# Attention's normalised input by features: a transposed load and GpSimd in place of TensorE transposes

**Trace summary.** How to read it: one execution, slowest core, us unless ns; L and a number is a source line. 1 busy time by engine, 2 the same in 40 slices (tenths; PEclk the granted TensorE clock), 3 DMA queues, 4 the chain that set the end, 5 groups by cost and what they waited for, 6 DMA issues and landing times. The chain is left out here.

```text
span 3516.4 us, 87586 instructions
## 1 busy us (share of the span) xinstructions
PE 3425.4 (97%) x28948; PEld 2924.2 (83%) x28948; DVE 2773.5 (79%) x6123; ACT 2617.6 (74%) x4556; POOL 1693.9 (48%) x1450
## 2 busy tenths in 40 slices
PE   5999999999999999999999999986999999999999
PEld 4888888888888888888888888865888888888888
DVE  6788888888888888888888888856777777777776
ACT  3778788888888887888888887875767666676765
POOL 1566666666666666666666665662121211212122
PEclk9999999999999999999999999988999999999999
DMA  4444444454544444444545444431121211111120
GB/s 134 128 122 140 124 134 135 122 147 115 146 123 140 125 136 129 128 141 118 150 116 145 121 142 124 128 103 63 61 72 48 72 51 69 66 53 72 48 72 37
DMA packets 412463, 377.95 MB, mean 107 GB/s; under 512 B 31857, under 2 KB 326897, under 8 KB 412402
## 3 DMA queue, kind: packets, MB, share of 16 engines
q1 hardware_dynamic: 412402, 377.16, 36.1%
HBM read 242.30 MB, written 134.22 MB: 107 GB/s over the span
## 5 line engine op out<-in xcount | busy, mean ns | idle before, releaser
L434 POOL TENSOR_TENSOR probs_lo<-probs,probs_hi 128x512 f16<-128x512 f32 x1024 | 1218.3, 1193 | 820.4 <-ACT probs L495 820.2
L488 ACT ACTIVATE probs_hi<-bank,exp_scale 128x512 f16<-128x512 f32 x1024 | 704.0, 687 | 288.9 <-PE bank L913 279.6
L495 ACT ACTIVATE probs<-bank,exp_scale 128x512 f32<-128x512 f32 x1024 | 706.2, 690 | 0.7 <-POOL probs_lo L434 0.7
L811 DVE TENSOR_REDUCE row_max<-bank 128x2 f32<-128x512 f32 x1024 | 667.5, 683 | 11.7 <-PE bank L954 9.4
L1308 POOL TENSOR_TENSOR tanh_r<-tanh_r,y_sb 128x512 f32<-128x512 f32 x128 | 174.2, 1392 | 817.5 <-DVE tanh_r L1533 817.5
L954 PE MATMUL bank<-k_stack,q_stack 96*128 96x256 f16 x2048 | 397.0, 275 | 6.8 <-DVE row_max L811 5.9
L913 PE MATMUL bank<-q_stack,k_stack 97*128 97x256 f16 x2048 | 394.6, 274 | 1.5 <-ACT probs L495 1.5
L935 PE MATMUL bank<-v_sb,probs_hi 128*128 128x65 f16 x2048 | 321.6, 197 | 12.3 <-POOL probs_lo L434 4.9
L984 PE MATMUL bank<-ctx_hi,wk_hi 128*128 128x256 f32 x1024 | 312.8, 305 | 17.2 <-DVE ctx_lo L719 15.4
L984 PE MATMUL bank<-xn_hi,wq_hi 128*128 128x256 f32 x1024 | 310.6, 303 | 0.1
L938 PE MATMUL bank<-v_sb,probs_hi 128*128 128x65 f16 x2048 | 310.0, 191 | 0.0
(11 more groups left out here) (177 smaller groups left out, 10827.4 us busy)
## 6 DMA issues: line engine op xcount, KB each, us to landing
k_stack<-parts_dram SPq DMA_DIRECT2D x384, 128.0 KB, 2.9
q_stack<-parts_dram SPq DMA_DIRECT2D x384, 128.0 KB, 2.9
ctx_raw<-in_ctx_t SPq DMA_DIRECT2D x64, 512.0 KB, 4.6
x_sb<-in_x SPq DMA_DIRECT2D x128, 256.0 KB, 3.3
parts_dram<-parts_k SPq DMA_DIRECT2D x128, 256.0 KB, 3.0
parts_dram<-parts_q SPq DMA_DIRECT2D x128, 256.0 KB, 2.5
res<-in_x SPq DMA_DIRECT2D x128, 256.0 KB, 2.8
x_dram<-res SPq DMA_DIRECT2D x128, 256.0 KB, 3.0
```

Of the source, the lines that this page charges most:

```text
L434: nc.gpsimd.tensor_tensor(probs_lo[u % HALVES][:, :, :], probs[u % 2][:, :, :], probs_hi[u % HALVES][:, :, :], ALU.subtract).then_inc(prob ...
L488: nc.scalar.activation(probs_hi[u % HALVES][:, :, :].rearrange("p a t -> p (a t)"), st_bank[u % 2][:, :], ACT.Exp, scale=exp_scale[:, n % ...
L495: nc.scalar.activation(probs[u % 2][:, :, :].rearrange("p a t -> p (a t)"), st_bank[u % 2][:, :], ACT.Exp, scale=exp_scale[:, n % 2:n % 2 ...
L811: nc.vector.tensor_reduce(row_max[:, u, :], s_bank[u % 2][:, :].rearrange("p (j t) -> p j t", j=T), AX.X, ALU.max).then_inc(max_ready, 1)
```

**Starting point.**

| | us |
|---|---|
| time, median of 3 (lowest to highest) | 3518.22 (3517.92 to 3519.23) |
| the profiled execution's own time | 3518.19 |
| its span in the profile | 3516.4 |
| PE busy (TensorE matmuls) | 3425.4, 97% |
| DVE busy (VectorE) | 2773.5, 79% |
| ACT busy (ScalarE) | 2617.6, 74% |
| POOL busy (GpSimd) | 1693.9, 48% |
| landing of a 512 KB load of `ctx_raw` | 4.6 |
| landing of a 256 KB load of `x_sb` | 3.3 |

**Computes.**

```python
def _layernorm(x, axis=-1, eps=1e-05):
    m = jnp.mean(x, axis=axis, keepdims=True)
    v = jnp.var(x, axis=axis, keepdims=True)
    return (x - m) / jnp.sqrt(v + eps)

# attention: Q from _layernorm(x), K and V from ctx_1024
Q = query @ Wq.T + bq
K = key @ Wk.T + bk
V = value @ Wv.T + bv
energy = jnp.einsum('bhqd,bhkd->bhqk', Q, K) / scale
attn = jax.nn.softmax(energy, axis=-1)
x = jnp.einsum('bhqk,bhkd->bhqd', attn, V)
return x @ Wo.T + bo
# whole kernel
x = x + jnp.tanh(g_xattn[0]) * _L0_xattn_ref(_layernorm(x, axis=-1), ctx_1024, ctx_1024, ...)
x = x + jnp.tanh(g_ffn[0]) * _L0_ffn_ref(_layernorm(x, axis=-1), ...)
```

**Modification.** x is also passed in transposed and loaded with features on partitions (`xt`, two buffers). Mean and variance still come from the token-major x, ten slots earlier, and in the same step the scale (`rstd`) and shift (`centre`) are written to DRAM and read back as rows spread to all partitions (`norm_rows`). GpSimd multiplies each of four 128x256 chunks of `xt` by the scale row and adds the shift row, in eight slots. ScalarE and VectorE make `xn_hi` and `xn_lo` from `xt` in SBUF; ScalarE's normalising pass and TensorE's transposes are gone.

```diff
+        SCALE_SLOTS = (8, 9, 11, 12)
+        SHIFT_SLOTS = (13, 15, 0, 1)
...
+            def load_input(b, n):
+                if n >= 1:
+                    sp.wait_ge(ln_step, 2 * T * (b - 1) + T)
+                for j in range(T):
+                    sp.dma_start(x_sb[j][:, :], x[b, j * P:(j + 1) * P, :]).then_inc(x_in[j], DMA_INC)
+                if n >= 2:
+                    sp.wait_ge(xt_lo, 2 * (b - 1))
+                sp.dma_start(xt[n % 2][:, :, :], x_t[b, :, :].rearrange("(c p) t -> p c t", p=P))\
+                    .then_inc(xt_in[n % 2], DMA_INC)
+
+            def spread_norm(b, n):
+                if n == B - 1:
+                    sp.wait_ge(xt_lo, 2 * (B - 1))
+                sp.wait_ge(centre_ready, b + 1)
+                for i in range(2):
+                    for j in range(T):
+                        sp.dma_start(norm_dram[i, j * P:(j + 1) * P].rearrange("(p o) -> p o", o=1),
+                                     norm[:, i, j:j + 1]).then_inc(norm_saved, DMA_INC)
+                sp.wait_ge(norm_saved, 4 * DMA_INC * (b + 1))
+                for i in range(2):
+                    sp.dma_start(norm_rows[:, i, :], norm_dram[i:i + 1, :].to_broadcast([P, S]))\
+                        .then_inc(norm_in, DMA_INC)
...
                     stack_k_upper(s - 1, n - 1, has(n - 4))
                     stack_q(s - 1, n - 1, 1)
-                if has(n + 1):
-                    for j in range(T):
-                        if n >= 0:
-                            sp.wait_ge(xt_psum, 2 * s + j + 1)
-                        sp.dma_start(x_sb[j][:, :], x[s + 1, j * P:(j + 1) * P, :]).then_inc(x_in[j], DMA_INC)
                 if n == -1:
+                    load_input(0, 0)
                     load_weights()
                     load_context(1, 1)
                 if has(n):
                     save(s, n, 0, 0, parts_k, k_lo_ready, k_saved)
                     save(s, n, 1, 0, parts_k, k_lo_ready, k_saved)
+                if has(n + 2):
+                    load_input(s + 2, n + 2)
+                if has(n + 1):
+                    spread_norm(s + 1, n + 1)
...
+            def scale_input(b, n, c):
+                if c == 0:
+                    pool.wait_ge(norm_in, 2 * DMA_INC * (b + 1))
+                    pool.wait_ge(xt_in[n % 2], loaded(b, n))
+                part = xt[n % 2][:, c, :]
+                nc.gpsimd.tensor_tensor(part, part, norm_rows[:, 0, :], ALU.mult).then_inc(xt_scaled, 1)
+
+            def shift_input(b, n, c):
+                pool.wait_ge(xt_scaled, C * b + c + 1)
+                part = xt[n % 2][:, c, :]
+                nc.gpsimd.tensor_tensor(part, part, norm_rows[:, 1, :], ALU.add).then_inc(xt_ready, 1)
...
-                    if k == 13 and has(n + 1):
+                    if k == 3 and has(n + 1):
...
                     if has(n - 2):
                         probs_rest(s - 2, n - 2, k)
+                    if k in SCALE_SLOTS and has(n + 1):
+                        scale_input(s + 1, n + 1, SCALE_SLOTS.index(k))
+                    if k in SHIFT_SLOTS[:2] and has(n + 1):
+                        shift_input(s + 1, n + 1, SHIFT_SLOTS.index(k))
+                    if k in SHIFT_SLOTS[2:] and has(n):
+                        shift_input(s, n, SHIFT_SLOTS.index(k))
...
             def transposed_hi(b, n, j):
-                act.wait_ge(xt_psum, 2 * b + j + 1)
+                act.wait_ge(xt_ready, C * b + 2 * j + 2)
                 if n > 0:
                     act.wait_ge(q_psum, 2 * b)
-                nc.scalar.activation(xn_hi[:, :, j * P:(j + 1) * P], acc[1 - j][:, :].rearrange("p (c t) -> p c t", c=C),
-                                     ACT.Copy).then_inc(xt_hi, 1)
+                cs = slice(2 * j, 2 * j + 2)
+                nc.scalar.activation(xn_hi[:, cs, :], xt[n % 2][:, cs, :], ACT.Copy).then_inc(xt_hi, 1)
...
-                    if k == 15 and has(n + 1):
-                        normalised(s + 1)
...
-            def transposed_lo(b, j):
+            def transposed_lo(b, n, j):
                 dve.wait_ge(xt_hi, 2 * b + j + 1)
-                at = slice(j * P, (j + 1) * P)
-                nc.vector.tensor_tensor(xn_lo[:, :, at], acc[1 - j][:, :].rearrange("p (c t) -> p c t", c=C),
-                                        xn_hi[:, :, at].bitcast(F32), ALU.subtract).then_inc(xt_lo, 1)
+                cs = slice(2 * j, 2 * j + 2)
+                nc.vector.tensor_tensor(xn_lo[:, cs, :], xt[n % 2][:, cs, :], xn_hi[:, cs, :].bitcast(F32),
+                                        ALU.subtract).then_inc(xt_lo, 1)
...
+                    if k == 1 and has(n + 1):
+                        statistics(s + 1, n + 1)
+                    if k == 2 and has(n + 1):
                         dve.wait_ge(ln_step, 2 * T * (s + 1) + T)
-                        if n >= 0:
-                            dve.wait_ge(xn_ready, 2 * (s + 1))
...
-                    if k == 11 and has(n + 1):
-                        statistics(s + 1, n + 1)
-                    if k == 12 and has(n + 1):
+                    if k == 2 and has(n + 1):
                         variance(s + 1)
-                    if k == 15 and has(n + 1):
-                        layer_norm(s + 1)
+                    if k == (7 if n == -1 else 4) and has(n + 1):
+                        layer_norm(s + 1, n + 1)
...
-                    else:
-                        pe.wait_ge(xt_lo, 2 * s + 1)
+                    elif has(n - 4):
+                        pe.wait_ge(x1_ready, 2 * (s - 4) + 2)
+                    elif n >= 1:
+                        pe.wait_ge(q_lo_ready, 2 * s)
                 last = transposed_product("k", ctx_hi[n % 2], ctx_lo[n % 2], pair, acc[pair], half)
...
-                            pe.wait_ge(xt_lo, 2 * s + 2)
+                            pe.wait_ge(k_lo_ready, 2 * s + 1)
...
-                    if k in (1, 3) and has(n):
-                        transpose_x(s, n, k // 2)
```

More of the change, by code:

```diff
@@ L32, with attention_pass @@
 I32 = mybir.dt.int32
-def attention_pass(nc, psum, early, eye_sb, minus_half, mix_weights, x, ctx_t, g, wq_t, bq, wk_t, bk, wv_t, bv,
-                   wo_t, bo, eye, parts_dram, x1):
+def attention_pass(nc, psum, early, eye_sb, minus_half, mix_weights, x, x_t, ctx_t, g, wq_t, bq, wk_t, bk, wv_t, bv,
+                   wo_t, bo, eye, parts_dram, norm_dram, x1):
     B, S, D = x.shape
@@ L111, in attention_pass @@
         eps = sb("eps_a", [P, T], F32)
-        rstd = sb("rstd_a", [P, T], F32)
-        centre = sb("centre_a", [P, T], F32)
+        norm = sb("norm_a", [P, 2, T], F32)
+        rstd, centre = norm[:, 0, :], norm[:, 1, :]
         ctx_raw = [sb(f"ctx_raw{i}", [P, C, S], F32) for i in range(2)]
@@ L146, in attention_pass @@
         res = [sb(f"res{j}", [P, D], F32) for j in range(T)]
+        xt = [sb(f"xt{i}", [P, C, S], F32) for i in range(2)]
+        norm_rows = sb("norm_rows", [P, 2, S], F32)
         ones_row = o_rest[0][0:1, 0, :, :].rearrange("p h d -> p (h d)")
@@ L178, in attention_pass @@
         centre_ready = sem("centre_ready")
-        xn_ready = sem("xn_ready")
-        xt_psum = sem("xt_psum")
+        xt_in = [sem(f"xt_in{i}") for i in range(2)]
+        norm_saved = sem("norm_saved")
+        norm_in = sem("norm_in")
+        xt_scaled = sem("xt_scaled")
+        xt_ready = sem("xt_ready")
         xt_hi = sem("xt_hi")
@@ L446, in step @@
                     pool.wait_ge(w_lo_ready["q"], 1)
+                    pool.wait_ge(xt_scaled, C)
+                    pool.wait_ge(xt_ready, 2)
                     for i, stack in enumerate(k_stack):
@@ L458, in step @@
                         pool.wait_ge(var_ready, s + 2)
-                        nc.gpsimd.tensor_tensor(rstd[:, :], var_eps[:, :], minus_half[:, 0:T], ALU.pow)\
-                            .then_inc(rstd_ready, 1)
+                        if n >= 0:
+                            pool.wait_ge(norm_saved, 4 * DMA_INC * (s + 1))
+                        nc.gpsimd.tensor_tensor(rstd, var_eps[:, :], minus_half[:, 0:T], ALU.pow).then_inc(rstd_ready, 1)
                     if has(n - 2):
                         probs_rest(s - 2, n - 2, k)
+                    if k in SCALE_SLOTS and has(n + 1):
[4 more added lines that the diff above has]
+                        shift_input(s, n, SHIFT_SLOTS.index(k))
                 if n == B + 1:
@@ L537, in context_hi @@
                 nc.scalar.activation(ctx_hi[n % 2][:, cs, :], raw, ACT.Copy, scale=scale).then_inc(ctx_hi_ready, 1)
[L539 to L543, removed]
             def output_hi(b, n, j):
@@ L823, in variance, with layer_norm @@
                     nc.vector.bn_aggr(mean_var[:, j, :], stats[:, j, :]).then_inc(ln_step, 1)
-            def layer_norm(b):
+            def layer_norm(b, n):
                 dve.wait_ge(rstd_ready, b + 1)
-                nc.vector.scalar_tensor_tensor(out=centre[:, :], in0=mean_var[:, :, 0], scalar=-1.0, in1=rstd[:, :],
+                if n >= 1:
```

(15 more changed lines are left out.)

**After the run.** The kernel now needs 13.1% more time.

| | before | changed |
|---|---|---|
| time, median, us | 3518.48 | 3981.9 |
| lowest to highest, us | 3517.92 to 3519.23 | 3972.25 to 3982.64 |
| span of the profiled execution, us | 3516.4 | 3980.8 |
| POOL busy, us | 1693.9 | 2071.9 |

The changed kernel takes 1.1311 times as long (95% interval 1.1297 to 1.1325): 463 us more, 7.2 us for each of the 64 items. The forecast was 3472 us.

The account below looks back on a forecast made before the run. TensorE was taken to bound the attention pass: 56 us saved by dropped transposes, minus 6 us for a later start, gives 50 us less, minus a little for late buffers: 3472 us, range 3440 to 3525.

Parts of the forecast that it names:

- TensorE bounds the attention pass, and without the 2 x 4 transposes it saves 0.88 us an item, 56 us.: Attention pass: TensorE busy 1399.61 of 1400.00 us; two groups of four input transposes at 0.44 us removed, 64 items, 56 us.
- A later start: Start of the kernel: the first item was to start about 6 us later, taken off the 56 us gained.
- The round trip queues behind 1.5 MB but arrives nearly in time, since there are 12 us.: Scale and shift through DRAM, behind about 1.5 MB: nearly in time, some 12 us between key projections and GpSimd's first multiplication.
- The way to the other side: Round trip 3 us late in GpSimd's in-order queue, TensorE losing 1.5 us an item, 96 us: 3564 us; chance of slower 0.22.
- GpSimd runs about 1 us late, and the buffers hide it.: GpSimd before its subtractions: about 1 us late from added operations, hidden by two buffers of probs and a three-head lag.
- The share of time: GpSimd's busy share: from 64% to 78%, with eight 128x256 operations of 0.64 us, about 5.1 us an item, added.
- The move of the variance steps frees a little on GpSimd.: GpSimd before its subtractions, idle 1.00 to 2.13 us there: variance steps moved to an earlier slot free a little more.

**Why the prediction was wrong.**

**Main cause.** The changed kernel takes 463 us more, and about 355 us are lost because scale and shift are written to DRAM as 512 separate packets of 4 bytes an item. SyncE waits 7.9 us for these writes before it can issue the read-back and the residual loads behind it. GpSimd, which works in order, waits for the rows that are read back (468.7 us in the whole run). The low parts of the probabilities behind this wait come late, and TensorE runs dry: of its 189 idle us from 600 to 2000 us, 125.1 are waits for them. With the same 2 KB written in 64 packets of 32 bytes instead (constants, from 16 partitions; every wait and all else kept), SyncE's wait fell to 3.0 us and the time from 3981.9 to 3622.5 us. Whether the number of packets, their size or the number of partitions weighs, no run separates.

The parts below are differences between kernels, each measured against the kernel before: the changed kernel was 13.11% slower, with 32-byte packets 3.03%, without the round trip 2.83%, with GpSimd's eight operations cut to 16 columns as well 1.13%, and with the statistics also moved one slot earlier it was 1.00% faster. 1% is 35.2 us; taken off in another order, the shares might differ.

| part | measured, us |
|---|---|
| 4-byte packets (13.11 - 3.03%) | +355 |
| the rest of the round trip (3.03 - 2.83%; the intervals overlap) | +7 |
| GpSimd's eight operations, 256 columns against 16 (2.83 - 1.13%) | +60 |
| statistics in VectorE's slot 1 (1.13 + 1.00%) | +75 |
| all else, transposes and normalising pass left out included | -35 |

Point by point:

- *TensorE bounds the attention pass, and without the 2 x 4 transposes it saves 0.88 us an item, 56 us.* The bound was right: each later loss came in as idle time of TensorE or as its lower clock. The gain exists, and its size was about right: with the round trip gone, GpSimd's operations cut to 16 columns and the statistics moved, the kernel took 3482.64 us, 0.9900 of before. From 600 to 2000 us TensorE was busy 34.9 us an item there and 35.9 before (39.6 and 39.0 items in 1400 us), 1.0 us less. But it is still idle for 18 of the 1400 us, 0.46 us an item or about 29 us in all, which leaves about the 35 us. A later start was right in kind for the changed kernel: the first input copy came at 37.7 us instead of 29.2.
- *The round trip queues behind 1.5 MB but arrives nearly in time, since there are 12 us.* This is the step that failed. The trip was priced by bytes in a queue, and the bytes ahead did not matter: in one traced item the DMA engines moved nothing from 1031 to 1036.4 us, and SyncE still waited for the writes. With the writes issued ahead of the x loads it still waited 7.3 us an item (4013.66 us). The trip took 15.9 us in that item, from the first write at 1026.57 us to GpSimd's first multiplication at 1042.46, and GpSimd was free for it at 1035.19, 8.6 us after that write and not some 12. What mattered was the form of the writes, and it could have been read from the diff: one element from each of 128 partitions, four times. By the Trainium skill's "DMA: Bandwidth & Descriptors", section "Rules for kernel authors", a non-contiguous last dimension becomes one descriptor per element. The trace agrees: the packets under 512 bytes rose from 31857 to 71793, of which 64 x 512 = 32768 are these writes, one for each element. The same page of the Trainium skill, section "Specifications", adds that transfers under 512 bytes fall short of line rate. The 32-byte packets are below that too, and with them SyncE's wait was still only 3.0 us.
- *The way to the other side: rows 3 us late, 1.5 us an item, 96 us.* The mechanism was named and given too little: GpSimd waited 7.28 us in one traced item, and the kernel lost 7.2 us an item. But the wait for the rows was only the first to show. With GpSimd not waiting for the rows at all the kernel still took 3866.39 us, and with the multiplications three to four slots later 4006.13 us, because the residual loads stand behind the same wait of SyncE and GpSimd then waited for them (135.8 and 141.2 us from 600 to 2000 us). The forecast looked at one consumer of the trip, not at what else the waiting queue holds back.
- *GpSimd runs about 1 us late, and the buffers hide it.* Wrong. The share of time was right as an average where no trip stops GpSimd (77% from 600 to 2000 us in the kernel without it, 78% forecast), though one multiplication took 0.88 us on average and not 0.64. But the work sits in slots 8 to 1 of the next step, and from slot 9 on GpSimd then has no pause. ScalarE's input copy waits for its last additions, VectorE's low part behind that copy takes up to 1001 ns instead of 695, and the row maxima that TensorE needs come later. Cutting the eight operations to 16 columns, in the kernel without the round trip, brought TensorE's waits for these maxima from 61.3 to 36.6 us (600 to 2000 us) and gave back 60 us.
- *The move of the variance steps frees a little on GpSimd.* What the two statistics cost on VectorE, moved from its slot 11 to slot 1, was put at nothing. Their 1.28 us stood ahead of the row maxima, just behind a copy that VectorE already waits 2.95 us for. One slot earlier, in that wait, they let TensorE's waits for the row maxima fall from 36.6 to 17.5 us (600 to 2000 us), and the time fell from 3556.45 to 3482.64 us.
- *Not in the forecast: the clock.* An idle TensorE came back at half its clock: after 3 us without work the granted clock was 0.50 and 0.53 for the next 6 us, then 1.00 again. The Trainium skill's "TensorE: Matmul & The Clock Gate", Part 1, has the array fall to 1.2 GHz when idle; the trace agrees with its 0.50. From 600 to 2000 us the mean granted clock was 0.94, about 84 us of full speed beside the 189 us of idle time, so by this estimate the clock makes some three tenths of what TensorE lost there. No run measured it by itself.

**What to carry to other kernels.**

Count packets and look at their size, not only bytes: a column with one element on each of 128 partitions makes 128 packets, and 512 of them cost 7.9 us of waiting where 64 packets with the same bytes cost 3.0. When a queue that issues in order is made to wait for a transfer, list everything behind the wait and who needs it; taking away one consumer's wait only shows the next one. An operation moved on an engine off the bound is a change of its own: price it by what stands behind it in its new slot, here 1.28 us of statistics ahead of the row maxima for 75 us in all.

**What the runs showed of the hardware that was not expected.**

- Writes can have left the DMA engines long before they are reported complete. With 4-byte packets the median time from the end of the last packet to the read-back was 5.7 us over the 64 items of the changed kernel, with no packet of any transfer in between; with 32-byte packets it was 1.1 us. What passes in that time the traces do not show.
- Small stalls of TensorE are paid for again in its clock: in the kernel without the round trip about 2 us of gaps were followed by a granted clock of 0.50 from 1037 to 1039 us, while before the change the clock was 1.00 from 600 to 2000 us.
- VectorE's operations with two operands in SBUF get longer with GpSimd's work. Its low part of the context took a median of 746 ns before (longest 1720) and 1139 ns in the changed kernel (longest 1807). In the kernel without the round trip it took 879 ns (longest 1754), and with GpSimd's eight operations cut to 16 columns there 815 ns (longest 1236). The low part of the input took 694 ns at most before, when one operand came from the banks `acc`; from two operands in SBUF it took up to 1230 ns in the changed kernel, and 695 at most with the operations cut. GpSimd's own 128x256 multiplications varied from 722 to 1239 ns, and why is not shown. The changed kernel's row (duration ns min/median/max):

```profile
L769 DVE SCALAR_TENSOR_TENSOR ctx_lo<-ctx_raw,ctx_scale,ctx_hi x128: 730/1139/1807, 23.2 to 2742.0; 128x512 fp32r<-128x512 f32 x128
```

  The Trainium skill's "GPSIMD Engine Reference", section "Specifications", says that GpSimd shares its SBUF interfaces with VectorE, with contention when a VectorE instruction has two SBUF inputs, which agrees. What it costs TensorE no run measured by itself.
